# Group statistics of two layers: their place in the step, one operation for both layers, and the order of the opening loads

### What does this kernel compute?

```python
def _gn(v, G=32, eps=1e-5):
    m = jnp.mean(g, axis=(1, 2, 4), keepdims=True)
    s = jnp.var(g, axis=(1, 2, 4), keepdims=True)
    return ((g - m) / jnp.sqrt(s + eps)).reshape(v.shape)
...
x = x + _L0_conv_ref(_gn(x), ...)   # layer A: windows shifted by 3, mask, scale 128 ** -0.5
x = x + _L1_conv_ref(_gn(x), ...)   # layer B: no shift, relative bias table, scale 32 ** -0.5
# each: qkv = xw @ qkv_w + qkv_b; attn = softmax(q k^T * scale + table)
#       out = (attn @ v) @ proj_w + proj_b
```

### Which lines change?

- Opening loads: `qkv_w` and the two bias vectors of a layer become one array `w_in`, loaded in one transfer; the one of layer A starts when the fifth strip is there, identity and output weights of A when the eighth is. The second image's strips 8 to 10 go ahead of the mask, 11 and 12 ahead of the weights of B, and the first three wait for the seventh strip. Each of these has a semaphore of its own.
- First image: mean, deviation, spread and variance are taken by VectorE from the PSUM columns; GpSimd does only the power. The weights of A are split on ScalarE (high part) and GpSimd (low part); those of B on VectorE in steps 2 and 3.
- Image ends: `bn_aggr` of A moves from the A step to the B step behind it, that of B likewise; the copies and the spread run once for both layers over two columns; the spread runs one step after the means (behind the normalising, in the B step) and not at the start of phase 4; in the interleaved part `publish` runs one step earlier, at the end of the step's work ahead of `normalise_probs`.
- TensorE's warm-up products are 20, 3 and 7 in place of 9, 3 and 8.

```diff
-EARLY_STATS = {-2: range(STRIPS, STRIPS + 3), -1: range(STRIPS + 3, STAT_LEAD)}
+STAT_CHUNKS = {-2: range(STRIPS, STRIPS + 3), -1: range(STRIPS + 3, STRIPS + 5), 0: range(STRIPS + 5, STAT_LEAD + 1)}
 BIAS_STEPS = 14
-WARM = (9, 3, 8)
+WARM = (20, 3, 7)
+W_IN = 3 * CH + 4
 STEPS = 2 * TOTAL
...
-PE_SLOT_START, PE_SLOT_K, PE_SLOT_V = 114, 129, 160
-CHAN, MEAN, PAD, SPREAD, VAR = {"A": 1, "B": 2}, 3, 3, 4, 4
...
+        def copies(s, image):
+            return rounds[s, image] - rounds["A", 0]
+        def columns_of(together):
+            if len(together) == 2:
+                return slice(0, 2)
+            return slice(0, 1) if together[0][0] == "A" else slice(1, 2)
         def group_means(pe, together):
 
...
         def group_variances(pe, together):
 
-            for s, image in together:
-                at_least(pe, spread_out[s], image + 1)
-            columns = spreads[:, :] if len(together) == 2 else spread[together[0][0]]
-            sums_to = stat_cols if len(together) == 2 else stat_col[together[0][0]]
-            nc.tensor.matmul(sums_to, group_avg[:, :], columns, start=True, stop=True).then_inc(gvar_mm, 1)
-        def mean_copy(act, s, image):
-            at_least(act, gmean_mm, rounds[s, image])
-            nc.scalar.copy(gmean[s][:, :], stat_col[s]).then_inc(gmean_out[s], 1)
-        def var_copy(act, s, image):
-            at_least(act, gvar_mm, rounds[s, image])
-            nc.scalar.activation(gvar[s][:, :], stat_col[s], ACT.Identity, bias=eps[:, :]).then_inc(gvar_out[s], 1)
+            at_least(pe, spread_out, rounds[together[0]])
+            cols = columns_of(together)
+            nc.tensor.matmul(stat_cols[:, cols], group_avg[:, :], spreads[:, cols], start=True, stop=True)\
+                .then_inc(gvar_mm, 1)
+        def mean_copy(act, together):
+            at_least(act, gmean_mm, rounds[together[0]])
+            cols = columns_of(together)
+            nc.scalar.copy(gmeans[:, cols], stat_cols[:, cols]).then_inc(gmean_out, 1)
+        def var_copy(act, together):
+            at_least(act, gvar_mm, rounds[together[0]])
+            cols = columns_of(together)
+            nc.scalar.activation(gvars[:, cols], stat_cols[:, cols], ACT.Identity, bias=eps[:, :])\
+                .then_inc(gvar_out, 1)
...
-        def load_weights(queue, s):
-            queue.dma_start(w_qkv[s][:, :], qkv_w[s]).then_inc(consts_in[s], 16)
-            queue.dma_start(w_proj[s][:, :], proj_w[s]).then_inc(consts_in[s], 16)
-            queue.dma_start(b_qkv[s][:, :], qkv_b[s].rearrange("(t p) -> p t", p=CH)).then_inc(consts_in[s], 16)
-            queue.dma_start(b_proj[s][:, :], proj_b[s].rearrange("(p o) -> p o", o=1)).then_inc(consts_in[s], 16)
+        def low_weights(engine, queue, s):
+            queue.wait_ge(w_split[s], 1)
+            engine.tensor_tensor(w_lo[s][:, :], w_in[s][:, 0:2 * CH], w_hi[s][:, :].bitcast(F32),
+                                 ALU.subtract).then_inc(weights_ready[s], 1)
...
             for strip in range(STRIPS):
                 load(strip)
+            sp.wait_ge(x_loaded[STRIPS - 2], 16)
+            for strip in range(STRIPS, STRIPS + 3):
+                load(strip)
             sp.dma_start(mask_tab[:, :, :], mask).then_inc(mask_in, 16)
-            load_weights(sp, "B")
-            for strip in range(STRIPS, LEAD):
+            for strip in range(STRIPS + 3, STRIPS + 5):
                 load(strip)
+            sp.dma_start(w_in["B"][:, :], weights["B"]).then_inc(w_loaded["B"], 16)
+            for strip in range(STRIPS + 5, LEAD):
+                load(strip)
+            sp.dma_start(w_proj["B"][:, :], proj_w["B"]).then_inc(proj_loaded["B"], 16)
...
-            def spread_of(s, img):
-                pool.wait_ge(gmean_out[s], img + 1)
-                done = in_turn(nc.gpsimd.tensor_tensor(dev[s][:, :], chan[s][:, 0:1], gmean[s][:, :], ALU.subtract))
+            def spread_of(together):
+                pool.wait_ge(gmean_out, copies(*together[0]))
+                cols = columns_of(together)
+                done = in_turn(nc.gpsimd.tensor_tensor(devs[:, cols], chans[:, cols, 0], gmeans[:, cols], ALU.subtract))
                 pool.wait_ge(pool_step, done)
-                done = in_turn(nc.gpsimd.tensor_tensor(dev2[s][:, :], dev[s][:, :], dev[s][:, :], ALU.mult))
+                done = in_turn(nc.gpsimd.tensor_tensor(squares[:, cols], devs[:, cols], devs[:, cols], ALU.mult))
                 pool.wait_ge(pool_step, done)
-                nc.gpsimd.tensor_tensor(spread[s], dev2[s][:, :], chan[s][:, 1:2], ALU.add)\
-                    .then_inc(spread_out[s], 1)
+                nc.gpsimd.tensor_tensor(spreads[:, cols], squares[:, cols], chans[:, cols, 1], ALU.add)\
+                    .then_inc(spread_out, 1)
 
             def publish(s, img):
 
-                pool.wait_ge(gvar_out[s], img + 1)
-                done = in_turn(nc.gpsimd.tensor_tensor(grstd[s][:, :], gvar[s][:, :], minus_half[:, :], ALU.pow))
+                pool.wait_ge(gvar_out, copies(s, img))
+                i = "AB".index(s)
+                done = in_turn(nc.gpsimd.tensor_tensor(grstd[s][:, :], gvars[:, i:i + 1], minus_half[:, :], ALU.pow))
                 pool.wait_ge(pool_step, done)
                 if img > 0:
                     pool.wait_ge(norm_done, step_number(s, img * STRIPS - 1) + 1)
-                for to, of in ((cur_mean[s], gmean[s]), (cur_rstd[s], grstd[s])):
-                    nc.gpsimd.tensor_tensor(to[:, :], of[:, :], zero[:, :], ALU.add).then_inc(stats_cur[s], 1)
+                for to, of in ((cur_mean[s][:, :], gmeans[:, i:i + 1]), (cur_rstd[s][:, :], grstd[s][:, :])):
+                    nc.gpsimd.tensor_tensor(to, of, zero[:, :], ALU.add).then_inc(stats_cur[s], 1)
...
-            def statistics(phase, s, image):
-                if phase == SPREAD:
-                    spread_of(s, image)
-                elif s == "B":
+            def pad_written(phase, s, image):
+                if s == "B":
                     pool.wait_ge(x1_written, (image + 1) * STRIPS)
                     pad_image(image)
 
-            spread_of("A", 0)
-            publish("A", 0)
+            def opens_image(st, settled):
+                return st is not None and st.strip % STRIPS == 0 and (ALONE + 4 <= st.n < STEPS - ALONE) == settled
+            low_weights(nc.gpsimd, pool, "A")
+            pool.wait_ge(first_var, 1)
+            nc.gpsimd.tensor_tensor(cur_rstd["A"][:, :], gvars[:, 0:1], minus_half[:, :], ALU.pow)\
+                .then_inc(stats_cur["A"], 1)
             pool.wait_ge(norm_done, 2)
 
             def step(u, before, prev, cur, nxt, after, later):
-                if later is not None and later.strip % STRIPS == 0:
+                if opens_image(later, False):
                     publish(later.stream, later.strip // STRIPS)
-                at_phase(cur, (SPREAD, PAD), statistics)
+                together = images_at(cur, SPREAD) if prev is None or prev.leads else []
+                if together:
+                    spread_of(together)
                 if later is not None and later.n > 1:
                     normalise(nc.gpsimd, pool, later)
                 if after is not None:
                     low_part(after)
+                at_phase(cur, (PAD,), pad_written)
+                together = images_at(prev, MEAN) if cur is not None and not cur.leads else []
+                if together:
+                    spread_of(together)
+                coming = step_at(u + 4)
+                if opens_image(coming, True):
+                    publish(coming.stream, coming.strip // STRIPS)
                 if cur is not None:
                     normalise_probs(cur, 0)
                     if cur.n != LAST:
@@ -523,9 +566,17 @@
             act.dma_start(group_avg[:, :], group_in).then_inc(group_loaded, 16)
...
-            act.wait_ge(x_loaded[3], 16)
-            load_weights(act, "A")
-            act.dma_start(ident[:, :], ident_in).then_inc(consts_in["A"], 16)
+            act.wait_ge(x_loaded[4], 16)
+            act.dma_start(w_in["A"][:, :], weights["A"]).then_inc(w_loaded["A"], 16)
+            act.wait_ge(x_loaded[STRIPS - 1], 16)
+            act.dma_start(ident[:, :], ident_in).then_inc(ident_loaded, 16)
+            act.dma_start(w_proj["A"][:, :], proj_w["A"]).then_inc(proj_loaded["A"], 16)
+            act.wait_ge(w_loaded["A"], 16)
+            nc.scalar.copy(w_hi["A"][:, :], w_in["A"][:, 0:2 * CH]).then_inc(w_split["A"], 1)
+            nc.scalar.activation(b_k_pair["A"][:, :], one_head[:, :], ACT.Copy,
+                                 scale=b_qkv["A"][:, 1:2]).then_inc(w_split["A"], 1)
+            nc.scalar.activation(b_q_scaled["A"][:, :], b_qkv["A"][:, 0:1], ACT.Copy,
+                                 scale=SCALE["A"]).then_inc(w_split["A"], 1)
 
...
-            mean_copy(act, "A", 0)
-            var_copy(act, "A", 0)
-            act.wait_ge(weights_ready["A"], 1)
+            act.wait_ge(w_split["A"], 3)
...
```

(117 more changed lines are left out.)

4 lines of the change are left out of this document (3 added, 1 removed).

### Where does the old version spend its time?

The page is one execution under the profiler, slowest core; times in us unless marked ns, Lnnn a source line. Parts: engine busy times, 40 slices in busy tenths (PEclk is TensorE's granted clock), DMA queues, the critical chain, the costliest instruction groups (busy, mean ns, idle before and its releaser), DMA issues.

```text
span 708.2 us, 37928 instructions; the slowest of 8 cores (704.4 to 708.2 us)
## 1 busy us (share of the span) xinstructions
PE 687.5 (97%) x15452; PEld 602.7 (85%) x15452; DVE 650.9 (92%) x1355; ACT 641.9 (91%) x1441; POOL 571.7 (81%) x641
## 2 busy tenths in 40 slices
PE   4799999999999999999999999999999999999997
PEld 4688888888888888888888888888888888888885
DVE  4699999999999999999999999999999999999997
ACT  1599999999999999999999999999999999999995
POOL 2488898888987988878888888878898797888862
PEclk8799999999999999999999999999999999999999
DMA  8410120111111111111111111000000000001111
GB/s 222 114 33 4 40 71 7 47 50 32 51 49 36 41 49 44 39 50 47 30 51 44 37 51 54 16 26 26 16 26 25 27 15 26 27 27 48 38 39 58
DMA packets 22463, 30.67 MB, mean 43 GB/s; under 512 B 4839, under 2 KB 21144, under 8 KB 22296
## 3 DMA queue, kind: packets, MB, share of 16 engines
q1 hardware_dynamic: 21176, 27.86, 13.2%
q10 hardware_dynamic: 1120, 0.40, 0.2%
HBM read 15.36 MB, written 12.85 MB: 40 GB/s over the span
## 4 chain that ended last, share of the span: by engine, by line
PE 79%; DVE 10%; issue 3%; POOL 3%; DMA 2%; ACT 2%; ACTq 0%; SPq 0%; DVEq 0%
PE low_banks L857 14%; PE low_banks L828 13%; PE low_banks L843 12%; PE o_banks L873 11%; PE q_bank L889 10%; PE q_bank L816 5%; PE q_bank L819 3%; POOL probs L340 3%; PE q_bank L817 3%; PE k_bank L816 2%; PE k_bank L819 2%; PE k_bank L817 2%; DVE sums L744 2%; DVE neg_max L682 2%; DVE logits L690 2%
## 5 line engine op out<-in xcount | busy, mean ns | idle before, releaser
L340 POOL TENSOR_TENSOR probs<-probs,inv_sums 128x392 f32<-128x392 f32 x255 | 211.7, 852 | 104.5 <-DVE inv_sums L752 104.4
L744 DVE TENSOR_REDUCE sums<-probs 128x8 f32<-128x392 f32 x256 | 136.2, 532 | 17.9 <-ACT probs L535 13.5
L690 DVE TENSOR_TENSOR logits<-low_banks,neg_max 128x392 f32<-128x392 f32 x256 | 132.7, 560 | 4.4
L843 PE MATMUL low_banks<-ident,probs 113*113 113x113 f32 x1024 | 128.3, 265 | 1.3
L843 PEld LDWEIGHTS low_banks<-ident,probs 113*113 113x113 f32 x1024 | 122.7, 178 | 7.3 <-POOL probs L340 3.5
L535 ACT ACTIVATE probs<-logits 128x392 f32<-128x392 f32 x256 | 124.4, 546 | 3.2 <-DVE logits L690 2.5
L485 POOL TENSOR_TENSOR xn_lo<-xn,xn_hi 128x392 fp32r<-128x392 f32 x128 | 121.3, 948 | 6.3 <-ACT xn_hi L568 6.3
L682 DVE TENSOR_REDUCE neg_max<-low_banks 128x16 f32<-128x784 f32 x128 | 123.1, 962 | 1.5
L828 PE MATMUL low_banks<-k_pair,q_t 64*49 64x98 f32 x4096 | 115.4, 250 | 0.7 <-ACT k_pair L548 0.5
L543 ACT COPY probs_t<-low_banks 128x392 f32<-128x392 f32 x256 | 111.8, 484 | 4.6 <-PE low_banks L843 4.1
L366 POOL TENSOR_SCALAR xn<-x1r,cur_mean_B,cur_rstd_B 128x392 f32<-128x392 f32 x64 | 109.3, 1707 | 1.3 <-issue 1.3
(11 more groups left out here) (104 smaller groups left out, 1214.6 us busy)
## 6 DMA issues: line engine op xcount, KB each, us to landing
out<-y_t SPq DMA_DIRECT2D x63, 196.0 KB, 3.6
xr<-in_x SPq DMA_DIRECT2D x56, 206.5 KB, 3.5
xr<-in_x SPq DMA_DIRECT2D x8, 295.0 KB, 3.8
bias_tab<-in_bias_rev SPq DMA_DIRECT2D x49, 0.8 KB
mask_tab<-in_mask SPq DMA_DIRECT2D x1, 392.0 KB, 8.7
w_qkv_B<-in_qkv_w_B SPq DMA_DIRECT2D x1, 192.0 KB, 7.5
w_qkv_A<-in_qkv_w_A ACTq DMA_DIRECT2D x1, 192.0 KB, 6.0
out<-y_t SPq DMA_DIRECT2D x1, 112.0 KB, 1.7
```

What stands on the lines that cost most here:

```text
L340: return engine.tensor_tensor(heads, heads, inv, ALU.mult)
L690: nc.vector.tensor_tensor(logits[:, half], pair_scores(half).rearrange("p (j h k) -> p j h k", h=2, k=N), top, ALU.add).then_inc(shifted, 1)
L744: nc.vector.tensor_reduce(sums[:, 2 * half:2 * half + 2, :].rearrange("p h j -> p (h j)"), heads_of(st, half).rearrange("p h j k -> p (h j ...
L843: last = nc.tensor.transpose(pt_banks[0:PAIR_ROWS, half, b * 128:b * 128 + PAIR_ROWS], probs[st.n % 2][0:PAIR_ROWS, 2 * half + h, 2 * pp:2 ...
```

### How fast was the old version?

| what | value |
|---|---|
| time, median of 3 (lowest, highest) | 709.45 us (709.34, 709.47) |
| the profiled execution: its time, span of its slowest core | 709.96 us, 708.2 us |
| spans of the cores, granted clock | 704.4 to 708.2 us, 0.990 to 0.997 |
| busy share: PE, DVE, ACT, POOL | 97%, 92%, 91%, 81% |
| 0 to 18 us: PE busy, granted clock, DMA share | 8.43 us, 0.83, 0.83 |
| 18 to 36 us: the same | 13.22 us, 0.79, 0.40 |
| 89 to 354 us: PE busy, DVE busy, granted clock | 264.06 us, 250.54 us, 1.00 |
| 354 to 620 us: the same | 265.71 us, 249.31 us, 1.00 |
| six spread operations on GpSimd of one image end, 0.19 us each | 241.57 to 242.96 us |

### What was predicted before the run?

The prediction saw TensorE over 99% busy except in the opening and at image ends. Gains of 6.5 + 4.1 + 1.2 = 11.8 us took 709.45 to 697.7 us, range 694.0 to 702.5.

### What happened to the run time?

Change in run time: -1.7%.

| | before | after |
|---|---|---|
| time, median (lowest, highest) | 709.46 us (709.34, 710.58) | 697.83 us (697.49, 698.18) |
| profiled execution: its time, span of its slowest core | 709.96, 708.2 us (core 0) | 698.18, 696.4 us (core 6) |
| spans of the eight cores | 704.4 to 708.2 us | 694.9 to 696.4 us |
| slowest core: start of the first, the fourth, the last strip's projection | 23.14, 37.80, 690.94 us | 15.62, 30.06, 679.18 us |

The ratio is 0.9834, with a 95% interval of 0.9821 to 0.9846: 11.6 us less. The two slowest cores show where the time went. At the fourth projection the changed kernel is 7.74 us ahead (37.80 - 30.06), at the last one 11.76 us.

A forecast was written before the change was run, and what follows sets the result against it.

The forecast's parts named there:

- The opening: Before TensorE has work: 6.5 us gained, from a first product near 16.6 us; 3 us less if weights or mask land late.
- the image ends: At six ends with interleaved layers: 4.1 us from moving the aggregations and 1.2 us from the merged spread.
- the largest term: The opening's 6.5 us, from ending VectorE's wait for layer A's constants, faster small operations and strips loading alone.
- The step that failed: In the opening: without VectorE's wait for five constant loads, the old chain brings the first product to 18.1 us.
- First image's strips loaded without other traffic: In the opening: loading the strips alone should take off about 0.5 us.
- The first image's small operations on VectorE: In the opening: moving five small operations and their hand-overs to VectorE should take off about 1 us.
- Moving the aggregations to a light step: At six image ends, two aggregations each: 0.34 of each 0.44 us back, 12 x 0.34 = 4.1 us.
- One spread for both layers: At image ends: the merged spread halves GpSimd's six small operations, 0.2 us for each of six ends, 1.2 us.
- The way to a slower kernel: Earlier publishing stalls TensorE over 1 us per image end, late second-image strips lose the opening gain: 711 us; slower 0.03.

### Why the time fell by 11.6 us, and where the prediction missed its way

The forecast was 697.7 us and 697.83 was measured. That agreement is partly luck. The opening was counted at 6.5 us and gave 7.7, the image ends were counted at 5.3 us (4.1 and 1.2) and everything behind the opening gave 4.0; the two errors cancel. And the largest term came about in another way than the one given.

**Main cause: the first image's loads and the first weights no longer share the DMA engines with later traffic.** Before, mask, weights of layer B and the second image's strips were issued right behind the first image, from 4.5 us on. The changed kernel issues them after the seventh strip has landed. The first weights then land in 2.5 to 3.5 us; with only the old order of loads put back they took 7.0 to 8.0, and the kernel took 702.58 us, 4.75 more than the 697.83 of the change. It ran on a chip where the kernel before was slower as well, and against that one the order is worth 3.7 us. From the other side, the old kernel with those loads merely held back took 707.05 us where it otherwise took 711.00, again 3.7 by the ratio. That is the largest single part of the opening's 7.7 us (the fourth projection at 30.06 us in place of 37.80).

**The step that failed: "With that wait gone alone, the old chain would bring the first product to 16.81 + 1.3 = 18.1".** The prediction read that VectorE waited until 21.14 us for five constant loads, the identity last, and took the wait for the cause. With the wait for identity and output weights taken away, the old kernel took 709.01 us beside 709.86: VectorE waited as long for the 0.5 KB output bias, issued ahead of the identity. Waiting for weights and projection biases alone gave 707.60 beside 711.00, with the first product at 19.5 us on the median core and still at 22.7 on the slowest one, as 1.5 KB of biases took 11.6 us to land there (in the profiled execution, the slowest of five). The old kernel with every wait kept and only the later loads held back had its first product at 17.2 to 18.6 us. A wait names the transfer that came last; what made all of them late was the queue beside it. The Trainium skill, "DMA: Bandwidth & Descriptors", section "Queues, rings and completion order", says that the queues of SP and ACT have rings on the same 16 DMA engines, and that each engine goes round among the queues that have work. The trace agrees: the weights are on ACT's queue, and 3.5 or 8.0 us depended on what SP's queue held.

**A term that the prediction did not have: the clock of the first step.** Late weights cost twice. On the slowest core before, TensorE sat idle for 4.1 us in front of the first product and then ran the first step at a granted clock of 0.50, the 1.2 GHz level: 5.80 us, all of them busy. After, with 0.66 us idle, the clock was 1.00 and the step took 4.25. Of the 7.74 us between the two slowest cores at the fourth projection, 7.52 are there at the first one and 1.55 come from this step. 1.33 are given back in the two steps behind it, almost all by strips that come late, as told below. On the median core this first step is 1.2 us shorter. With the old order of loads put back the step took 4.9 to 5.8 us again, so a part of what the order costs is this.

**First image's strips loaded without other traffic, counted at 0.5 us: measured 0.5 to 1.0.** The aggregation of the first image starts at 12.2 us on the median core before and at 11.2 after. On the chip of the later runs it starts at 12.3 with the old order of loads put back, and at 11.8 with the new order. The cores of one run of before lie 1.3 us apart in this (11.4 to 12.7), so one core would not have told.

**The first image's small operations on VectorE, counted at 1 us: 0.8 in the traces.** With them back on ScalarE and GpSimd the first normalising comes 4.2 us after the aggregation in place of 3.4 (medians over the cores), and the kernel took 698.95 us. Against the kernel before on that chip its ratio is that of the change, so the times alone do not confirm it.

**Moving the aggregations to a light step, counted as 12 x 0.34 = 4.1 us: the mechanism right, the size too large.** This is VectorE's `bn_aggr`, 0.37 us, once for each image and layer. With both aggregations back in the heavy step the kernel took 700.24 us, so their place is worth 2.4. Where the effect is whole it is larger than assumed (0.78 us an image end, both steps), and VectorE's small slack did not limit it: the light step that took the aggregation stays at 5.19. But only three ends give it whole, and two give 0.44. The prediction took the pattern of one end for all six, and the sixth lies where only layer A runs, so that it gives nothing. Where one layer runs alone every step is like the others, and an aggregation moved there only moves its cost: one step near the end grew from 5.31 to 5.75 us, one that starts at 40.62 us from 5.31 to 5.62 (median core).

**One spread for both layers, counted at 1.2 us: close.** 4.0 us came behind the opening and the aggregations account for 2.4, which leaves 1.6. At a whole end the step after the spread fell from 5.42 to 5.19 us, and a step just behind the publications from 5.28 to 5.18. With spread and publication back in time, but still joined, the first stayed at 5.19 and the second was 5.28 again (698.26 us, 0.4 more). So the joining is worth the 0.23, and the new places of spread and publication gained the 0.10 and did no harm. The change joins ScalarE's copies as well as GpSimd's spread, and no run tells the two apart.

**The way to a slower kernel, a publication that stalls TensorE and late strips of the second image, did not occur, but the late strips have a price.** Strips of the second image do hold VectorE on the slowest core, in three waits of 1.20, 1.97 and 0.52 us, and its second step takes 4.94 us where that of the other cores takes 3.60 to 3.62. Still the first mask add stands at 20.0 to 21.5 us over the cores, against 25.4 to 29.1 before.

**Longer warm-up: no term of the sum, and no visible effect.** TensorE's granted clock was 0.50 from 12 to 18 us before, after TensorE had sat idle from 9.4 to 13.2 us, and 1.00 throughout 9 to 27 us after. But those were warm-up products. With the old, shorter warm-up in the changed kernel the third projection was where it is with the longer one, and the kernel took 698.53 us. Up to 0.7 us of that may be real; it was not settled.

What stays open: the rest of the opening. Of its 7.7 us the order of loads accounts for 3.7 to 4.75 and the chain for 0.8, which leaves 2 to 3 us (an estimate, as the parts need not add up). Shorter waits are a candidate, since on the old kernel alone they gave 3.1 to 3.4 us; joining weights and biases into one transfer and splitting them on ScalarE and GpSimd are others. No run undid any of these alone.

### What carries over to other kernels?

When an engine waits long for a small transfer at the start, do not only ask whether it needs that transfer yet: look at landing times of everything issued around it, and hold back what is not needed until the first data is in. Take the slowest core for this, as a scattered landing sets the time of the whole chip. When a fixed piece of work has to go into a pipeline of unlike steps, put it into the step with slack, and count its gain over all places where it happens, not from the best one. When a total comes out right, compare its terms before you believe the reasons.

### What did the runs show of the hardware?

- Small transfers are hit at least as hard as large ones, and unevenly. In the old order of loads 1.5 KB of biases took 6.1 to 8.0 us over the cores (in another run 11.6 on one), with the later loads held 2.8 to 3.7; for 192 KB of weights it was 5.4 to 6.3 and 3.0 to 3.8. The weight split of the kernel before started between 18.07 and 21.14 us over the eight cores, and the spans go with it: 704.4 us on the core with 18.07, 708.2 on the one with 21.14. After the change all cores lie within 1.5 us.
- The granted clock and the products did not always agree. With the short warm-up, core 2 shows a granted clock of 1.00 from 12 to 18 us, yet 16 warm-up products of 128 columns took 3.76 us; in the changed kernel 14 of them took 1.81 us at the same granted clock, and in the kernel before 16 took 3.71 us at a granted clock of 0.50. The windows of that core and that run, columns: stretch, length, busy (and count) of PE, PEld, DVE, ACT, POOL, granted clock, DMA share, GB/s.

```profile
12.00:15.00 3.00, 3.00 (x15) 3.00 (x16) 0.68 (x4) 0.38 (x3) 1.30 (x2) 1.00 0.98 240
15.00:18.00 3.00, 3.00 (x16) 3.00 (x15) 2.29 (x5) 0.94 (x2) 1.66 (x2) 1.00 0.93 270
```
